# A Perceiver block on one core: Wo, V and Wout by token tile, with the normalisations and the head stage between the projection chunks

## The diff under test

Wo, the V part of the QKV projection and Wout are computed in chunks: a chunk is one token tile with one half of the columns, both weight units in a row. The second normalisation of a tile follows the Wo chunk of the next tile. The links of the head stage of each tile stand between the V chunks and the first Wout chunks; ScalarE copies V out of PSUM instead of VectorE, and the residual rows come back tile by tile. The third normalisation stands between the last Wout chunks, and the logits are formed directly by token, with the tokens as the stationary operand, so that their copy and transposition fall away. The front and back of a head tile are cut into four functions (transposes of q and k, scores, transposes of the weights, outputs) with the matmuls of before. PSUM banks and semaphore counts are adapted, and a few loops are unrolled.

The diff, cut to its core (for ScalarE, VectorE and TensorE, in this order):

```diff
+    def by_tile(base):
+        for g in range(2):
+            for half in range(2):
+                unit("out_ready", base + 4 * (g + 1))
...
-    projection(O_WO, 2)
-    projection(O_QKV, 6)
-    projection(O_WOUT, 2)
+    by_tile(O_WO)
+    projection(O_QKV, 4)
+    by_tile(O_QKV + 16)
+    by_tile(O_WOUT)
...
-            pool.dma_start(xq[:, 0:TT * D], x_mid_d).then_inc(x_mid_loaded, 16)
+            for t in range(TT):
+                pool.wait_ge(ho_ready, t + 1)
+                pool.dma_start(x[:, t, :], x_mid_d[:, t * D:(t + 1) * D]).then_inc(x_mid_loaded[t], 16)
...
+            split(U_WO + 3)
             ot_hi(7, 7)
-
-            for k in range(U_WO, U_QKV):
-                split(k + AHEAD)
-            norm(1, O_LN2)
-            with act.Fori(0, 3) as i:
-                for k in range(RING):
-                    split(U_QKV + k + AHEAD, RING, i)
+            split(U_QKV)
+            split(U_QKV + 1)
+            norm(1)
+            for k in range(U_QKV + 2, U_QKV + 12):
+                split(k)
+            def v_copy(n):
+                act.wait_ge(out_ready, O_QKV + 16 + n + 1)
+                if n == 0:
+                    act.wait_ge(x_mid_stored, 16)
+                g, t = n // TT, n % TT
+                act.activation(v[:, t, g * HALF:(g + 1) * HALF], ps[:, n % 2, :], ACT.Copy).then_inc(v_copied, 1)
...
+            v_copy(0)
+            heads_t(0)
+            v_copy(1)
+            heads_exp(0)
+            v_copy(2)
+            heads_t(1)
+            v_copy(3)
+            split(U_WOUT)
+            split(U_WOUT + 1)
+            heads_exp(1)
+            v_copy(4)
+            heads_t(2)
+            heads_p(0)
+            v_copy(5)
+            heads_hi(0)
+            heads_exp(2)
+            v_copy(6)
+            heads_t(3)
+            heads_p(1)
+            v_copy(7)
+            heads_hi(1)
+            heads_p(2)
+            heads_exp(3)
+            split(U_WOUT + 2)
+            heads_hi(2)
+            heads_p(3)
+            split(U_WOUT + 3)
+            heads_hi(3)
+            split(U_FFN)
+            split(U_FFN + 1)
+            norm(2)
+            split(U_FFN + 2)
             act.activation(small[:, 14, 29:30], eps[:, :], ACT.Exp).then_inc(y_done, 1)
-            act.wait_ge(logits_ready, 1)
-            act.activation(logits_t, ps[0:NE, 0, 0:TOK], ACT.Copy).then_inc(logits_out, 1)
...
+            def add(base, out, bank, g, t):
+                dve.wait_ge(out_ready, out + g * TT + t + 1)
+                to = x[:, t, g * HALF:(g + 1) * HALF]
+                dve.tensor_tensor(to, ps[:, bank, :], to, ALU.add).then_inc(evacuated, 1)
...
+            def add_and_norm(n, base, out, bank):
+                for t in range(TT):
+                    add(base, out, bank(t), 1, t)
                     dve.wait_ge(evacuated, base + TT + t + 1)
+                    moments(t)
+                    if t > 0:
+                        transposed_lo(n, t - 1)
+                    normalise(n, t)
+                transposed_lo(n, TT - 1)
             dve.wait_ge(x_reloaded, 16)
+            for t in range(TT):
+                add(O_WO, O_WO, t, 0, t)
+            split(U_QKV)
+            split(U_QKV + 1)
+            add_and_norm(1, O_WO, O_WO, lambda t: t)
...
+            def add_out(g, t):
+                if g == 0:
+                    dve.wait_ge(x_mid_loaded[t], 16)
+                add(E_WOUT, O_WOUT, t % 2, g, t)
             heads_scores(0)
             heads_norm(0)
-            for t in range(TT):
-                if t + 1 < TT:
-                    heads_scores(t + 1)
-                    heads_norm(t + 1)
-                heads_out(t)
-            dve.wait_ge(x_mid_loaded, 16)
-            residual(U_WOUT, O_WOUT, 4, 2, O_LN3)
+            heads_scores(1)
+            heads_norm(1)
+            split(U_WOUT)
+            split(U_WOUT + 1)
+            heads_scores(2)
+            heads_out(0)
+            heads_norm(2)
+            heads_scores(3)
+            heads_out(1)
+            heads_norm(3)
+            split(U_WOUT + 2)
+            add_out(0, 0)
+            heads_out(2)
+            split(U_WOUT + 3)
+            add_out(0, 1)
+            heads_out(3)
+            add_out(0, 2)
+            add_out(0, 3)
+            split(U_FFN)
+            split(U_FFN + 1)
+            add_and_norm(2, E_WOUT, O_WOUT, lambda t: t % 2)
+            split(U_FFN + 2)
...
+            def chunk(u0, out, g, t, bank):
+                for half in range(2):
+                    k = u0 + 2 * g + half
+                    unit_ready(k)
+                    for c in range(4):
+                        cc = 4 * half + c
+                        rows = slice(t * P, (t + 1) * P)
+                        cols = slice(c * HALF, (c + 1) * HALF)
+                        ins = three(ps[:, bank, :], act_hi[:, cc, rows], act_lo[:, cc, rows],
+                                    hi[:, k % RING, cols], lo[:, k % RING, cols], cc == 0, cc == C - 1)
+                ins.then_inc(out_ready, 1)
...
+            pe.wait_ge(ot_split, B - 2)
+            pe.wait_ge(s_evac, 4 * B)
+            for t in range(TT):
+                if t == 2:
                     turn_o(7)
+                elif t == 3:
                     pe.wait_ge(ot_split, B)
+                chunk(U_WO, O_WO, 0, t, t)
+            for t in range(TT):
+                pe.wait_ge(evacuated, O_WO + t + 1)
+                chunk(U_WO, O_WO, 1, t, t)
+                if t > 0:
+                    norm(1, t - 1)
             def before_qkv(half, t):
+                if half == 0 and t == 2:
+                    norm(1, 3)
+                pe.wait_ge(ln_lo, 2 * TT + 2 * t + half + 1)
+            projection(U_QKV, O_QKV, 0, before=before_qkv)
+            projection(U_QKV + 4, O_QKV + 8, 0)
...
+            def v_chunk(n):
+                if n < 2:
+                    pe.wait_ge(evacuated, O_QKV + 8 + n + 1)
+                else:
+                    pe.wait_ge(v_copied, n - 1)
+                chunk(U_QKV + 8, O_QKV + 16, n // TT, n % TT, n % 2)
+            def w_chunk(n):
+                if n < TT:
+                    pe.wait_ge(ho_split, n + 1)
+                if n < 2:
+                    pe.wait_ge(v_copied, 2 * TT - 1 + n)
+                else:
+                    pe.wait_ge(evacuated, E_WOUT + n - 1)
+                chunk(U_WOUT, O_WOUT, n // TT, n % TT, n % 2)
+            def logits(t):
+                pe.wait_ge(ln_lo, 4 * TT + 2 * t + 2)
+                rows = slice(t * P, (t + 1) * P)
+                for c in range(C):
+                    ins = three(ps[:, LOGITS_BANK, t * NE:(t + 1) * NE], act_hi[:, c, rows], act_lo[:, c, rows],
+                                wr_hi[:, c, :], wr_lo[:, c, :], c == 0, c == C - 1)
+                if t == TT - 1:
+                    ins.then_inc(logits_ready, 1)
+            v_chunk(0)
+            heads_t(0)
+            v_chunk(1)
+            heads_s(0)
+            v_chunk(2)
+            heads_t(1)
+            v_chunk(3)
+            heads_s(1)
+            v_chunk(4)
+            heads_t(2)
+            heads_p(0)
+            v_chunk(5)
+            heads_s(2)
+            heads_o(0)
+            v_chunk(6)
+            heads_t(3)
+            heads_p(1)
+            v_chunk(7)
+            heads_s(3)
+            heads_o(1)
+            heads_p(2)
+            w_chunk(0)
+            heads_o(2)
+            heads_p(3)
+            w_chunk(1)
+            heads_o(3)
+            w_chunk(2)
+            w_chunk(3)
+            w_chunk(4)
+            w_chunk(5)
+            norm(2, 0)
+            w_chunk(6)
+            norm(2, 1)
+            logits(0)
+            w_chunk(7)
+            norm(2, 2)
+            logits(1)
+            norm(2, 3)
+            logits(2)
+            logits(3)
```

More of the change, by code:

```diff
@@ L40 @@
 W_FFN = U_FFN - B * PER_BATCH
-O_LN1 = 0
-O_QK = O_LN1 + 8
+O_QK = 0
 O_V = O_QK + 16
 O_WO = O_V + 8
-O_LN2 = O_WO + 8
-O_QKV = O_LN2 + 8
+O_QKV = O_WO + 8
 O_WOUT = O_QKV + 24
-O_LN3 = O_WOUT + 8
-O_FFN = O_LN3 + 8
+E_WOUT = O_WOUT - 8
 CAP = 256
@@ L172, in perceiver_block @@
         x_mid_stored = sem("x_mid_stored")
-        x_mid_loaded = sem("x_mid_loaded")
+        x_mid_loaded = [sem(f"x_mid_loaded{t}") for t in range(TT)]
         ident_loaded = sem("ident_loaded")
@@ L189, in perceiver_block @@
         ln_hi = sem("ln_hi")
+        ln_turned = sem("ln_turned")
+        ln_lo = sem("ln_lo")
+        v_copied = sem("v_copied")
         kv_stored = [sem(f"kv_stored{s}") for s in range(2)]
@@ L463, in perceiver_block @@
         Y_BANK = (6, 2)
-        LN_BANK = (4, 0, 4)
+        LN_BANK = 4
+        LOGITS_BANK = 3
+        TQ_BANK, S_BANK, HO_BANK = 2, 6, 4
+        P_BANK = (6, 6, 2, 6)
         KEY_LAST, VALUE_LAST = "keys", "values"
@@ L494, in split, with deviation, transposed_hi, norm @@
                 act.activation(part(hi, k, kind), part(raw, k, kind), ACT.Copy).then_inc(hi_done, 1)
-            def norm(n, base, after=lambda t: None):
```

(195 more changed lines are left out.)

44 lines of the change are left out of this document (12 added, 32 removed).

## The program it belongs to

```python
def xattn(x, ctx, wq, wk, wv, wo):
    q, k_new, v_new = x @ wq.T, x @ wk.T, x @ wv.T
    k = concatenate([ctx, k_new], axis=1); v = concatenate([ctx, v_new], axis=1)
    return softmax(q @ k.T / sqrt(1024)) @ v @ wo.T

def attn(h, w_qkv, w_out):                 # 16 heads of 64
    q, v, k = split(h @ w_qkv.T)
    q, k = rope(q), rope(k)
    return softmax(causal(q @ k.T / 8)) @ v @ w_out.T

def ffn(x, Wg, Wu, Wd, Wr, temperature):   # 8 experts
    w = golden_weights(sigmoid(x @ Wr / temperature))
    return sum(w[e] * ((silu(x @ Wg[e]) * (x @ Wu[e])) @ Wd[e]) for e in range(8))

x = x + xattn(layernorm(x), ctx_2048, ...)
x = x + attn(layernorm(x), w_qkv, w_out)
x = x + ffn(layernorm(x), Wg, Wu, Wd, Wr, temperature)
```

## Where the time went without the edit

| | |
|---|---|
| median of three runs | 1402.16 us |
| the profiled execution, and its span | 1402.53 us, 1400.6 us |
| TensorE (PE) busy, share of the span | 1239.5 us, 88% |
| VectorE (DVE) busy | 860.9 us, 61% |
| ScalarE (ACT) busy | 624.8 us, 45% |
| chain that ended last | PE 68%, DVE 12%, DMA 10%, ACT 5%, issue 5% |
| mean DMA rate over the span | 199 GB/s |

### Profiler output for the unedited kernel

The page is one execution under the profiler, slowest core; times in us unless marked ns, Lnnn a source line. Parts: engine busy times, 40 slices in busy tenths (PEclk is TensorE's granted clock), DMA queues, the critical chain, the costliest instruction groups (busy, mean ns, idle before and its releaser), DMA issues.

```text
span 1400.6 us, 19354 instructions
## 1 busy us (share of the span) xinstructions
PE 1239.5 (88%) x7502; PEld 1070.3 (76%) x7502; DVE 860.9 (61%) x986; ACT 624.8 (45%) x552; POOL 94.0 (7%) x79
## 2 busy tenths in 40 slices
PE   4999977777878798999759669999999999999996
PEld 3888755555656587888648569898989898989894
DVE  6333588999999756644452756464646464646460
ACT  3111477787777633111351223535353535353431
POOL 0001000000000000000000001111111111111101
PEclk9999999999999799999869879999999999999998
DMA  7233599999999773223003316666656666666642
GB/s 301 92 128 136 190 303 337 318 332 342 325 338 334 262 292 120 91 94 116 31 26 135 150 46 238 184 238 184 237 164 239 183 238 180 240 180 239 180 148 32
DMA packets 67611, 278.04 MB, mean 199 GB/s; under 512 B 22024, under 2 KB 22168, under 8 KB 44784
## 3 DMA queue, kind: packets, MB, share of 16 engines
q1 hardware_dynamic: 57312, 245.58, 50.6%
q0 software_dynamic: 10256, 31.87, 7.8%
HBM read 258.55 MB, written 18.87 MB: 198 GB/s over the span
## 4 chain that ended last, share of the span: by engine, by line
PE 68%; DVE 12%; DMA 10%; ACT 5%; issue 5%; SPq 0%; POOL 0%; DVEq 0%; ACTq 0%; POOLq 0%
PE ps L1163 21%; PE ps L1165 21%; PE ps L1164 21%; DVE lo L702 5%; DMA raw<-context 4%; ACT hi L494 3%; DMA raw<-keys 3%; DMA raw<-new_values 1%; PE ps L1443 1%; PE ps L1308 1%; DVE stats L727 1%; DVE cols L792 1%; DMA out<-y,target 1%; ACT pth L628 1%; DVE attended L831 1%
## 5 line engine op out<-in xcount | busy, mean ns | idle before, releaser
L702 DVE TENSOR_TENSOR lo<-raw,hi 128x2048 fp32r<-128x2048 f32 (+1 forms) x240 | 538.1, 2252 | 244.2 <-ACT hi L494 226.3
L494 ACT ACTIVATE hi<-raw 128x2048 fp32r<-128x2048 f32 (+1 forms) x240 | 450.4, 1884 | 401.9 <-PE ps L1165 333.2
L1163 PE MATMUL ps<-act_hi,hi 128*128 128x256 f32 (+1 forms) x1152 | 341.2, 296 | 8.8 <-DVE act_lo L721 5.1
L1165 PE MATMUL ps<-act_hi,lo 128*128 128x256 f32 (+1 forms) x1152 | 340.0, 295 | 0.0
L1164 PE MATMUL ps<-act_hi,hi 128*128 128x256 f32 x1024 | 289.7, 283 | 0.0
L1163 PEld LDWEIGHTS ps<-act_hi,hi 128*128 128x128 f32 x1152 | 220.9, 192 | 15.0 <-DVE act_lo L721 5.5
L1165 PEld LDWEIGHTS ps<-act_hi,lo 128*128 128x128 f32 x1152 | 221.0, 192 | 5.2
L1164 PEld LDWEIGHTS ps<-act_hi,hi 128*128 128x128 f32 x1024 | 196.6, 192 | 0.3
L1163 PE MATMUL ps<-hi,act_hi 128*128 128x512 f32 x384 | 151.9, 396 | 2.4 <-DVE act_lo L947 2.4
L1164 PE MATMUL ps<-lo,act_hi 128*128 128x512 f32 x384 | 151.1, 393 | 0.0
L1165 PE MATMUL ps<-hi,act_lo 128*128 128x512 f32 x384 | 150.9, 393 | 0.0
(11 more groups left out here) (192 smaller groups left out, 1247.9 us busy)
## 6 DMA issues: line engine op xcount, KB each, us to landing
raw<-weights SPq DMA_DIRECT2D x128, 1024.0 KB, 4.8
raw<-keys SPq DMA_DIRECT2D x48, 1024.0 KB, 6.0
raw<-context SPq DMA_DIRECT2D x48, 1024.0 KB, 7.8
raw<-key_tail SPq DMA_DIRECT2D x8, 264.0 KB, 5.6
raw<-context SPq DMA_DIRECT2D x8, 260.0 KB
xq<-x_in SPq DMA_DIRECT2D x4, 512.0 KB, 6.4
new_keys_t<-kvs POOLq DMA_DIRECT2D x8, 256.0 KB, 3.0
new_values<-kvs POOLq DMA_DIRECT2D x8, 256.0 KB, 2.7
```

The lines of the kernel that those rows point to most:

```text
L494: act.activation(part(hi, k, kind), part(raw, k, kind), ACT.Copy).then_inc(hi_done, 1)
L702: dve.tensor_tensor(part(lo, k, kind), part(raw, k, kind), part(hi, k, kind), ALU.subtract).then_inc(lo_done, 1)
L1163: pe.matmul(out, a_hi, b_hi, start=first, stop=False)
L1165: return pe.matmul(out, a_lo, b_hi, start=False, stop=last)
```

## On the chip

The kernel now needs 2.9% less time.

The kernel takes 1360.21 us after the change (median of four runs, 1358.75 to 1364.01) against 1402.1 us before in the same comparison. The ratio is 0.9711 with a 95% interval of 0.9682 to 0.974: it is 41.9 us, or 2.9%, faster, between the 36 and 45 us that the interval allows.

A forecast was written before the change was run, and what follows sets the result against it. TensorE was taken to set the time, busy for 88% of the span, with gains where it waits. Savings of 28 + 2 + 5 + 3 = 38 us, all on the path, gave 1364 us, range 1355 to 1375.

The forecast's parts named there:

- the end of Wout and the router: Last Wout add to first router operation: 16.0 us falls to about 10, about 3 us moves ahead; minus 3 us.
- The head stage: Between V and Wout: other engines' work hides under chunks, TensorE's small work of 26 us stays of 54.9; minus 28 us.
- Wout's warm start: First Wout matmuls after the head steps: 0.23 us instead of 0.43 when cold; perhaps minus 2 us.
- Wo and the second normalisation: Last residual add to first QKV matmul: minus 7 us with warm start, less 2 for transposes moved into Wo; 5 net.
- The way to a slower kernel: Some twenty insertions each slow about 14 following matmuls, costing 2.8 us each, 56 in all: 1420 us; chance of slower 0.03.

## Afterwards

### Why the prediction was right in its sum and wrong in one of its terms

The prediction was 1364 us, with 1355 to 1375 as its range; 1360.21 us were measured. Its direction and its main step hold, but the term for the end of Wout and the router failed, and the others were larger than forecast.

The main cause is the head stage, which no longer holds TensorE alone. Before, it was a chain of short steps through three engines, 54.9 us at a granted clock of 0.75, in which TensorE was busy for 31.3. With its steps between V and Wout chunks (a chunk is one token tile with half of the columns), ScalarE and VectorE do their part under 5.5 us of matmuls, and the stage costs only TensorE's own small matmuls, 22.2 us. With nothing but the head stage put back in one piece, the stage took 54.8 us again and the kernel 1396.48 us, 36.3 us more than the changed one by the medians of two comparisons, and 31.0 us more within the traces, from the first V chunk to the last Wout add.

- **The head stage: forecast minus 28 us, and minus 2 for Wout's warm start.** The mechanism was right. The term was sized too small: the small work was put at 26 us, with outputs at 2 us a tile from a row of the cold stretch and scores at the same without a row; between chunks outputs take 0.9 to 1.1 us, scores 1.8, and all the small work 22.2 us. The gain is 32.7 us, and about 2.8 for some 14 Wout matmuls that run at 0.23 instead of 0.43 us. Of the 32.7 us, 23.6 are idle time of TensorE (54.90 less 31.28), and 9.1 are its own small matmuls, which run shorter at a granted clock of 1.00. The clock alone would have brought little of that: with TensorE kept busy by filler matmuls in its waits, at a granted clock of 0.97, the stage in one piece still took 52.6 us, since the steps on the other engines set its length.

- **Wo and the second normalisation: forecast minus 5 us net.** Wo to the first QKV matmul fell by 6.4 us (53.95 to 47.55), and QKV starts warm, which is six matmuls at 0.23 instead of 0.43 us, 1.3 us more. With the normalisation alone put back behind Wo the gap was 9.6 us and the kernel took 1369.96 us in one run.

- **The end of Wout and the router: forecast minus 3 us. This step failed.** It assumed that the last tile's normalisation and two tiles of logits take about 10 us. They take 16.5, against 16.0 before, and 4.4 us of transposes and logits moved ahead where 3 were forecast: this part loses 4.9 us instead of gaining 3, and 6.6 in the profiled execution, where the last Wout chunk was 1.7 us slower as well. The error is in the price of the logits. By token (tokens stationary, the eight columns of the router weights moving), they are 24 matmuls of 8 columns for each tile, and the two tiles left at the end took 10.15 us, at 0.21 us each and a granted clock of 0.50, where the 10 us of the forecast leave under 4 beside the 6.35 us of the last normalisation. With the logits by expert again (router weights stationary, 256 tokens moving), and the rest as changed, the kernel took 1354.0 us and that stretch 11.85.

- **The way to a slower kernel was that every insertion of small matmuls drops TensorE's clock.** It did not come about for the head steps: from 627.7 to 705.3 us, with all of them but none of the logits, the granted clock is 1.00. Behind the 24 matmuls of the first tile's logits it fell to 0.51, the level of 1.2 GHz, and eight matmuls of the last Wout chunk ran at 0.43 us: 1.7 us, not 56. Even that showed in this one trace alone; in four other traced kernels with the same logits in that place the clock stayed at 1.00 and the chunk took 5.6 us. The logits of the last two tiles are another matter: they ran at 0.50 in all five traces, but for the first few of them in one.

From QKV's start to the last Wout add the terms make 32.7 + 2.8 + 1.3 less 4.4 and 1.7, that is 30.7 us; the trace has 31.5 (236.0 to 204.5). With 6.4 from Wo, less 0.5 from the last stretch, this is 37.4 of the 38.4 us between the two spans. The forecast came within 4 us partly by luck: the head stage and Wo gave some 8 us more than forecast, and the logits took about as much away.

The 0.43 us of a cold 512-column matmul is what the Trainium skill has in "TensorE: Matmul & The Clock Gate", section "Wait — 56ns, not 53.3ns?": start to start is the number of columns over 1.2 GHz when cold. 512 over 1.2 GHz is 427 ns, and the cold Wout matmuls stand 0.427 us apart, so the trace agrees; at full clock the page has 215.7 ns and the matmuls here are 227 ns apart, so the measured figure is used.

### What to carry to other kernels

When a stage hops between engines in steps of one or two microseconds, what it costs is the chain, not TensorE's work in it; place its steps between independent matmul chunks longer than each hop, and ask of each tile whether the answer is there when its next step is issued. Price the small matmuls that remain by rows at the clock that they will run at, and count them: many matmuls with few moving columns can cost more at the end of a stage than fewer wide ones plus a copy and a transposition. Filling waits with dummy matmuls kept the clock up here but shortened the stage and Wout by only about 3 us, which the kernel's time didn't show; real work in place of the waits brought 31 us and more.

### What the runs showed of the hardware that was not expected

An 8-column matmul with a new 128x128 stationary operand is not cheap, and its pace follows TensorE's clock: the logits of the first tile ran 0.111 us apart at a granted clock of 1.00, those of the last two tiles 0.213 us apart at 0.50. The 256-column matmuls of the logits by expert (8 stationary columns) stood 0.117 us apart at 1.00: here 8 moving columns cost about what 256 do. The Trainium skill's page "TensorE: Matmul & The Clock Gate", section "LDWEIGHTS (loading the stationary operand)", puts the nanoseconds of a load at its columns over 1.2, which makes an estimate of 107 ns for 128 columns. The warm pace of 0.111 us is near that; the 0.213 us at the lower clock are twice it, and there the measurement decides.

The logits of the last two tiles, 48 such matmuls almost without a gap, ran for 10.1 us at a granted clock of 0.50 without its rising again: in the changed kernel, with the head stage in one piece, with all the fillers in it, and with the second normalisation behind Wo. With half the fillers the first few ran at full clock, and the rest at 0.50. With the logits by expert it stayed at 1.00 from the last Wout add to the router, although TensorE had longer waits there (busy for 8.67 of 11.85 us). At full clock the last 48 matmuls would have taken 48 x 0.111, about 5.3 us instead of 10.15 (an estimate from the first tile's pace), so nearly half of that stretch is clock. Why the clock fell there, and behind the first tile's logits in one trace of five (0.51 over 3.44 us, after 2.66 us at 1.00 without a gap), is not shown.

A 128x128 float32 matmul of the identity by the identity showed as two instructions and took 0.22 us at full clock, as two of the transposes of the normalisation do (0.87 us for eight).
